# Filler rows of the routed experts written in two pieces, and the shared down projection done token block by token block

**Trace summary.** How to read it: one execution, slowest core, us unless ns; L and a number is a source line. 1 busy time by engine, 2 the same in 40 slices (tenths; PEclk the granted TensorE clock), 3 DMA queues, 4 the chain that set the end, 5 groups by cost and what they waited for, 6 DMA issues and landing times.

```text
span 1793.0 us, 42308 instructions
## 1 busy us (share of the span) xinstructions
PE 1671.0 (93%) x15050; PEld 1113.9 (62%) x15051; DVE 1142.6 (64%) x2492; ACT 856.4 (48%) x1473; POOL 598.4 (33%) x613
## 2 busy tenths in 40 slices
PE   1989999999989999998899999999799899899899
PEld 0556656666556677665565656666466566677566
DVE  6776675666556666655565556665577577676675
ACT  3444443444356565653343334443466455454664
POOL 0333322444202322123342324343244544342343
PEclk9999999999999999999999999999899999999999
DMA  7322223333311111001010123333332122121011
GB/s 276 93 73 70 71 71 102 109 111 110 71 36 24 24 35 23 1 1 37 34 48 30 41 69 112 109 111 92 67 60 35 35 59 55 46 65 38 13 35 48
DMA packets 88168, 113.77 MB, mean 63 GB/s; under 512 B 9104, under 2 KB 76208, under 8 KB 87408
## 3 DMA queue, kind: packets, MB, share of 16 engines
q1 hardware_dynamic: 66640, 68.15, 13.4%
q0 software_dynamic: 21408, 43.93, 8.8%
HBM read 64.14 MB, written 47.90 MB: 62 GB/s over the span
## 4 chain that ended last, share of the span: by engine, by line
PE 61%; DVE 4%; issue 2%; ACT 2%; POOL 1%; DMA 0%; another core or an unknown queue 0%; DVEq 0%; SPq 0%; ACTq 0%; POOLq 0%
PE ps L1587 11%; PE ps L1589 10%; PE ps L1588 10%; PE ps L1807 3%; PE ps L1808 3%; PE ps L1791 2%; PE ps L1792 2%; PE ps L1603 2%; PE ps L1905 2%; PE ps L2064 2%; PE ps L2034 2%; PE ps L2046 1%; PE ps L1910 1%; PE ps L1869 1%; PE ps L2001 1%
## 5 line engine op out<-in xcount | busy, mean ns | idle before, releaser
L666 POOL DMA_INDIRECT routed<-work x142 | 136.6, 962 | 234.4 <-DVE work L1346 229.3
L1587 PE MATMUL ps<-xt_hi,wsh 128*128 128x512 f16 x512 | 195.0, 381 | 17.7 <-DVE aqkv_lo L1033 13.3
L1588 PE MATMUL ps<-xt_lo,wsh 128*128 128x512 f16 x512 | 194.8, 380 | 0.0
L1589 PE MATMUL ps<-xt_hi,wsh 128*128 128x512 f16 x512 | 194.8, 380 | 0.0
L1588 PE MATMUL ps<-later_lo,work 128*128 x568 | 185.6, 327 | 0.0
L1589 PE MATMUL ps<-later_hi,work 128*128 x568 | 185.6, 327 | 0.0
L1587 PE MATMUL ps<-later_hi,work 128*128 x568 | 185.5, 327 | 0.0
L794 ACT ACTIVATE work<-ps 128x512 f32<-128x512 f32 x128 | 76.4, 597 | 192.0 <-PE ps L1589 187.7
L602 POOL TENSOR_TENSOR rstd<-mv,eps 128x4 f32<-128x4 f32 x49 | 16.0, 327 | 426.2 <-DVE mv L1071 412.3
L1243 DVE SCALAR_TENSOR_TENSOR work<-ps,work 128x512 f32<-128x512 f32 x128 | 88.3, 691 | 99.2 <-ACT work L794 84.1
L1587 PE MATMUL ps<-wsh,work 128*128 128x256 f16 x512 | 141.9, 277 | 2.7 <-ACT work L785 1.7
(11 more groups left out here) (258 smaller groups left out, 4286.0 us busy)
## 6 DMA issues: line engine op xcount, KB each, us to landing
work<-expert_x SPq DMA_DIRECT2D x142, 129.0 KB
yg<-in_w_later SPq DMA_DIRECT2D x16, 510.0 KB
yg<-routed SPq DMA_DIRECT2D x8, 512.0 KB, 3.7
yg<-routed POOLq DMA_DIRECT2D x8, 512.0 KB, 6.0
later_hi<-routed SPq DMA_DIRECT2D x8, 512.0 KB, 3.7
later_hi<-routed POOLq DMA_DIRECT2D x8, 512.0 KB, 6.1
values<-wsh SPq DMA_DIRECT2D x8, 512.0 KB, 3.5
later_hi<-values SPq DMA_DIRECT2D x16, 256.0 KB, 5.4
```

The source lines that it names most:

```text
L666: nc.gpsimd.indirect_dma_start(routed[:, :], bass.IndirectOffsetOnAxis(m.homes[:, i:i + 1], 0), m.t_y[:, i % 4, :], None).then_inc(s[f"til ...
L1587: nc.tensor.matmul(out_, a[0], b[0], start=start, stop=False)
L1588: nc.tensor.matmul(out_, a[0], b[1], start=False, stop=False)
L1589: return nc.tensor.matmul(out_, a[1], b[0], start=False, stop=stop)
```

**Old kernel.**

| what | value |
|---|---|
| median of 3 runs (lowest to highest) | 1795.92 us (1794.82 to 1796.77) |
| the profiled execution's own time | 1794.82 us |
| its span | 1793.0 us |
| TensorE matmul busy | 1671.0 us, 93% |
| VectorE busy | 1142.6 us, 64% |
| ScalarE busy | 856.4 us, 48% |
| GpSimd busy | 598.4 us, 33% |
| mean granted clock of TensorE | 0.985 |

**Task.**

```python
def _L0_ffn_ref(x, w12, w3, shared_w1, shared_w2, shared_w3, router_w, expert_bias):
    N_EXPERTS, TOP_K, D_MODEL, HIDDEN, ROUTED_H = 8, 2, 256, 1024, 256
    xf = x.reshape(-1, d)
    shared = jax.nn.silu(xf @ shared_w1.T) * (xf @ shared_w2.T) @ shared_w3.T
    scores = jax.nn.sigmoid(xf @ router_w.T)
    _, top_idx = jax.lax.top_k(scores + expert_bias, TOP_K)
    ...
    h12 = jnp.einsum('td,ehd->teh', xf, w12)
    h1, h2 = jnp.split(h12, 2, axis=-1)
    h = jax.nn.silu(h1) * h2 * gates[:, :, None]
    routed = jnp.einsum('teh,edh->td', h, w3)
    return (shared + routed).reshape(b, s, d)
...
x = x + 0.5 * _L0_ffn_ref(_layernorm(x), ...)
x = x + _L0_attn_ref(_layernorm(x), ...)
x = x + 0.5 * _L0_ffn_ref(_layernorm(x), ...)
x = x + 0.5 * _L1_ffn_ref(...)
x = x + _L1_attn_ref(...)
x = x + 0.5 * _L1_ffn_ref(...)
```

**Change tried.** In the filler rows the home column is written by a DMA of its own from a constant with one set of 128 rows for each of 15 fills, so 15 DMAs of 128 four-byte elements are added in each of the two sublayers. VectorE then copies the home column where it took the minimum with a constant; one memset on GpSimd goes. In the down projection of the shared network block 0 did units 0 to 5, then block 2 units 0 to 5, then units 6 and 7 of block 0 behind their waits, units 6 and 7 of block 2, and then block 1; later block 3. After the change it is block 0, block 1, then blocks 2 and 3; the work between the halves now stands ahead of block 2, and the work handed in as `between` ahead of block 1 or block 3 as before.

```diff
--- before.py
+++ after.py
@@ -36,7 +36,6 @@
 ROWS = NE * REGION + DUMP * P
 TOKENS = NSEQ * SEQ
 RW = D + 2
-HOMELESS = 1e6
 
 FF = 1024
 FU = FF // P
@@ -83,7 +82,7 @@
 
 CONST_COLS = {"ident": 128, "ones": 128, "causal": 128, "cumref": 128, "tri": NE * NE,
               "window": 64, "heads": 2, "heads_ws": 2, "rowsel": 1, "iota": TILES, "regions": NE,
-              "home": TOPK * NSEQ * TPS, "nowhere": TILES}
+              "home": TOPK * NSEQ * TPS, "nowhere": NE + DUMP}
 
 
 def const_at(name):
@@ -173,7 +172,7 @@
         TOK = slice(PAD, PAD + SEQ)
 
 
-        WORK = 44032
+        WORK = 44288
         work = sb("work", [P, WORK // 4])
 
         class Carve:
@@ -301,7 +300,7 @@
             m.base = r([NE])
             m.count, m.tiles, m.end, m.jump = (r([NE]) for _ in range(4))
             m.more = r([NE, NSEQ * TPS])
-            m.tile_x, m.zeros = r([4, RW]), r([RW])
+            m.tile_x, m.zeros = r([4, RW]), r([D + 1])
             m.homes = r([TILES], I32)
             m.xn = (xn, m.tile_x)
             m.over, m.sums = r([TILES, NE]), r([2, TILES])
@@ -415,7 +414,7 @@
             return m
 
         expert_x = nc.dram_tensor("expert_x", (ROWS, RW), F32, kind="Internal").ap()
-        routed = nc.dram_tensor("routed", (TOPK * TOKENS + TILES * P, D), F32, kind="Internal").ap()
+        routed = nc.dram_tensor("routed", (TOPK * TOKENS + (NE + DUMP) * P, D), F32, kind="Internal").ap()
         values = nc.dram_tensor("values", (SEQ + 2 * PAD, D), F32, kind="Internal")
 
         WXT = 4
@@ -516,10 +515,11 @@
 
                 s, m = S[n], ffn0_space()
                 G0, T0 = earlier(n) * NSEQ, earlier(n) * TILES
-                sp.wait_ge(s["zeros_set"], 2 + 2 * earlier(n))
+                sp.wait_ge(s["zeros_set"], 1 + earlier(n))
                 for d in range(DUMP):
                     at = NE * REGION + d * P
-                    sp.dma_start(expert_x[at:at + P, :], m.zeros).then_inc(s["zero_filled"], 16)
+                    sp.dma_start(expert_x[at:at + P, 0:D + 1], m.zeros).then_inc(s["zero_filled"], 16)
+                    sp.dma_start(expert_x[at:at + P, D + 1:RW], const("nowhere")[:, NE + d:NE + d + 1], allow_slow_non_contiguous=True).then_inc(s["zero_filled"], 16)
                 if not earlier(n):
                     staging_left(sp)
                     for c in range(NSEQ * LPS):
@@ -529,8 +529,9 @@
                 sp.wait_ge(s["tab_ready"], 1 + 3 * earlier(n))
                 for e in range(NE):
                     row = sp.value_load(m.table[0:1, 2 * TILES + e:2 * TILES + e + 1], min_val=0, max_val=ROWS - P)
-                    sp.dma_start(expert_x[ds(row, P), :], m.zeros).then_inc(s["zero_filled"], 16)
-                sp.wait_ge(s["zero_filled"], 16 * (DUMP + NE) * (1 + earlier(n)))
+                    sp.dma_start(expert_x[ds(row, P), 0:D + 1], m.zeros).then_inc(s["zero_filled"], 16)
+                    sp.dma_start(expert_x[ds(row, P), D + 1:RW], const("nowhere")[:, e:e + 1], allow_slow_non_contiguous=True).then_inc(s["zero_filled"], 16)
+                sp.wait_ge(s["zero_filled"], 32 * (DUMP + NE) * (1 + earlier(n)))
                 sp.wait_ge(s["tab_ready"], 3 * (1 + earlier(n)))
                 for r in range(TOPK):
                     sp.wait_ge(s[f"scattered{r}"], 16 * (NSEQ + G0) * TPS)
@@ -632,8 +633,7 @@
                 s, m = S[n], ffn0_space()
                 G0, T0 = earlier(n) * NSEQ, earlier(n) * TILES
                 work_left(n)
-                nc.gpsimd.memset(m.zeros[:, 0:D + 1], 0.0).then_inc(s["zeros_set"], 1)
-                nc.gpsimd.memset(m.zeros[:, D + 1:RW], HOMELESS).then_inc(s["zeros_set"], 1)
+                nc.gpsimd.memset(m.zeros, 0.0).then_inc(s["zeros_set"], 1)
 
                 def dispatch(g, u):
 
@@ -1322,7 +1322,7 @@
                 def step(i, b, u, has):
                     if has(0):
                         dve.wait_ge(s["tile_hi"], i + 1 + T0)
-                        nc.vector.tensor_tensor(m.homes[:, ds(i, 1)], m.tile_x[:, u, D + 1:RW], const("nowhere")[:, ds(i, 1)], ALU.min)
+                        nc.vector.tensor_scalar(m.homes[:, ds(i, 1)], m.tile_x[:, u, D + 1:RW], 0.0, None, ALU.add)
                         nc.vector.tensor_tensor(m.t_lo[:, u % 2], ps[:, u % 2, 0:KT * P].rearrange("p (k t) -> p k t", k=KT),
                                                 m.t_hi[:, u % 2], ALU.subtract).then_inc(s["tile_lo"], 1)
                     if has(1):
@@ -1648,29 +1648,19 @@
                                 ins = mm3(ps[:, b + half, :], w, xt(u, k), k == 0, k == KT - 1)
                         ins.then_inc(s["up_ready"], 1)
 
-                    def down_units(t, units):
-                        sl = slice(t * P, (t + 1) * P)
-                        for q in units:
-                            ins = mm3(ps[:, 6 + t // 2, (t % 2) * D:(t % 2 + 1) * D], (h[0][:, q, sl], h[1][:, q, sl]),
-                                      both(wsh3, slice(q * D, (q + 1) * D)), q == 0, q == SU - 1)
-                        return ins
-
-                    def down_first():
-                        pe.wait_ge(s["y_taken"], (g + G0) * 2 + 2)
-                        down_units(0, range(SU - 2))
-                        down_units(2, range(SU - 2))
-                        for q in range(SU - 2, SU):
-                            pe.wait_ge(s["h_hi_ready"], (g + G0) * SU + q + 1)
-                            pe.wait_ge(s["h_lo_ready"], (g + G0) * SU + q + 1 + PRODS)
-                            down_units(0, range(q, q + 1))
-                        down_units(2, range(SU - 2, SU))
-
                     def down(half, between=None):
-                        if half == 0:
-                            down_first()
-                        if between is not None:
-                            between()
-                        down_units(2 * half + 1, range(SU)).then_inc(s["y_ready"], 1)
+                        pe.wait_ge(s["y_taken"], (g + G0) * 2 + half + 1)
+                        for t in range(2 * half, 2 * half + 2):
+                            if t == 2 * half + 1 and between is not None:
+                                between()
+                            sl = slice(t * P, (t + 1) * P)
+                            for q in range(SU):
+                                if t == 0 and q >= SU - 2:
+                                    pe.wait_ge(s["h_hi_ready"], (g + G0) * SU + q + 1)
+                                    pe.wait_ge(s["h_lo_ready"], (g + G0) * SU + q + 1 + PRODS)
+                                ins = mm3(ps[:, 6 + half, (t % 2) * D:(t % 2 + 1) * D], (h[0][:, q, sl], h[1][:, q, sl]),
+                                          both(wsh3, slice(q * D, (q + 1) * D)), q == 0, q == SU - 1)
+                        ins.then_inc(s["y_ready"], 1)
 
                     for q in range(SU):
                         up(q)
@@ -2148,7 +2138,7 @@
         "iota": np.broadcast_to(np.arange(TILES)[None], (P, TILES)),
         "regions": np.broadcast_to(np.arange(NE)[None] * REGION, (P, NE)),
         "home": np.arange(TOPK * NSEQ * TPS)[None] * P + p,
-        "nowhere": TOPK * TOKENS + np.arange(TILES)[None] * P + p,
+        "nowhere": TOPK * TOKENS + np.arange(NE + DUMP)[None] * P + p,
     }
     return np.concatenate([np.asarray(c[n], np.float32) for n in CONST_COLS], 1)
```

**Effect.** New time over old: 1.0104, so slower.

| | before | after |
|---|---|---|
| median (lowest to highest) | 1795.37 us (1794.74 to 1796.77, 4 runs) | 1814.82 us (1810.92 to 1815.32, 4 runs) |
| ratio, 95% interval | | 1.0104 (1.0087 to 1.0120) |
| profiled execution: own time, span | 1794.82, 1793.0 us | 1819.44, 1817.6 us |
| mean granted clock of TensorE | 0.985 | 0.980 |
| TensorE matmul busy | 1671.0 us | 1682.3 us |

The kernel is 1.04% slower, about +19 us; +10 us was forecast. The profiled execution of the kernel after is 4.6 us above its median, so what it shows adds up to +24.6 us of span. The same kernel was profiled once more later, in an execution of 1811.08 us, 16.2 us of span more than the kernel before; it stands in the last column.

A forecast was written before the change was run, and what follows sets the result against it. TensorE, busy for 93% of the span, was taken to bound both sublayers. Plain bodies 5.6, last 1.6, first -2.8, second 2 and sequence 6 3.6 summed to +10 us, so 1806 us, allowed 1799 to 1813.

The forecast's parts named there:

- small writes: SyncE's filling: some 3 us longer, but SyncE sits 6.6 us afterwards until the scatters land, so nothing was expected.
- The stall in a plain body: Down projection, units 6 and 7: TensorE waits about 0.7 us for VectorE's low parts; eight bodies give 5.6 us.
- the forecast's rival: Waits behind the down projection absorb stalls, earlier routing saves its waits: about 1791 us; chance of over 0.2% faster 0.05.
- The first body: Sequence 0: router 2.6 us earlier shortens the mask wait, less a 1.2 us stall: -1.4 us each, -2.8 in all.
- The second body: Sequence 1: transposes reached earlier but not fed earlier, so about 1 us lost each time, 2 in all.
- Sequence 6: Down projection: tile 0's landing fixed, 24 matmuls now behind it hide only tile 1's wait: +1.8 us, 3.6 in all.
- VectorE's copy instead of a minimum: Expert tiles: the 128x1 minimum turned copy should count for nothing, as TensorE sets the pace.
- The last bodies: Last body of each sublayer: the stall at units 6 and 7 costs about 1.6 us for the two.

**Why the direction was right and the size was not.**

The forecast was 1806 us, +10 us, with a range up to 1813; the kernel took 1814.8, +19 us, ratio 1.0104 (1.0087 to 1.0120). The main cause is the order of the shared down projection: put alone into the kernel before, it cost a factor of 1.0060 (1.0041 to 1.0079), about 11 us. The filler rows in two pieces, alone, cost a factor of 1.0015 (1.0003 to 1.0027), about 3 us. What remains up to 19 us is within the intervals of these three ratios, or a cost of both together; that was not settled.

Two steps of the forecast failed above all. It counted every matmul behind the longer wait for the first tile of routed rows (tile 0) at full clock, and it put the added small writes at nothing. The sizes below are from one profiled execution, the slowest of ten (1819.4 us), and from a second one of the same kernel (1811.1 us); where the two differ, both are given.

**The stall in a plain body (one sequence of the shared network, here 2 to 5): right.** The forecast said that TensorE reaches unit 7 of the first token block after 21 matmuls instead of 39, 0.7 us before its low part is there. The trace of the kernel after shows gaps of 0.31 and 0.57 us where steps are 0.11, which is 0.66 us, and sequences 2 to 5 grew by 2.6 us in each sublayer (2.8 forecast). So the forecast's rival, waits behind the down projection that absorb the stalls, falls. With the old order put back in those sequences alone the distances between their down projections shrank by 3.1 us in all, and the kernel was 3.6 us faster in the median, though the intervals of the two ratios overlap.

**The first body (sequence 0): the wait goes, but the gain was over-sized.** The forecast took 1.4 us off in each sublayer: 2.6 us for the router moved up, less a stall of 1.2. Two sizes in that were wrong. In the first sublayer the wait for the mask that could be saved was only 1.87 us, not 2.6, and the stall measured 1.7 us, not 1.2. That leaves about nothing, and the body did come out even, within 0.1 us, in the second profile and with the new order alone, at a clock of 1.00; in the slower profile, at a granted clock of 0.84 over its first 11 us, it lost 1.1 us. In the second sublayer the wait had been 3.13 us, and the body gained 1.6 us.

**The second body: 1.0 us forecast, 1.4 measured**, in both sublayers and both profiles. TensorE waits 0.4 us for ScalarE's high part of unit 6 and 0.6 for VectorE's low part of unit 7, and still 0.8 and 0.4 us for the transposed rows.

**Sequence 6, which runs the first two tiles inside its down projection: the clock was left out, and this is the biggest miss in the slower profile.** The forecast took tile 0's landing as fixed and allowed 1.8 us for reaching it 24 matmuls early. It measured 5.9 us in the first sublayer and 2.9 in the second; in the second profile it measured 4.1 and 0.2, with the new order alone 2.7 and 2.9, and with the fills in two pieces alone 0.5 and -0.6. Two things were left out:

- Tile 0's rows come later. The wait for them was 1.03 us before and 4.75 after. Of the 3.7 us more, 1.5 is that the rows came later by 9.1 us while the body had started 7.7 us later; the rest is the order.
- A wait that long can cost again afterwards. TensorE issued nothing for 4.7 us and then ran at a granted clock of 0.53 for 6.4 us: its 24 matmuls of block 2 came 0.21 us apart instead of 0.11, 2.5 us more for those alone. By the Trainium skill, "TensorE: Matmul & The Clock Gate", Part 1, the clock falls to half for an idle engine and activity releases it; the trace agrees here, with 1.00 ahead of the wait and 0.53 behind it. It is not so after every such wait: in the second profile one of 3.39 us was followed by 1.00.

How much of the miss is clock can be estimated. Over the 25 us from the start of this down projection the granted clock was 1.00 and 0.93 before, 0.86 and 0.86 after, and 0.93 and 1.00 in the second profile. Counting 25 us times what is missing to 1.00 as lost, the stretch costs 1.1 to 2.4 us at full clock in all four cases, close to the 1.8 forecast. The rest is low clock, and no run shows what decides how much of it an execution gets.

With sequence 6 alone put back to the old order, the wait at tile 0 was 0.40 us in the first sublayer, the clock behind it 1.00, and the stretch came to -0.6 us against the kernel before instead of +5.9; in the second sublayer the wait was 1.66 us, the clock 0.72 and the stretch +0.8 us instead of +2.9.

The scatter between executions goes with the clock too. Ten executions of the kernel after in all ran from 1808.8 us at a mean granted clock of 0.986 to 1819.4 at 0.980. By an estimate, a mean lower by 0.006 over 1813 us is 10.9 us of full-speed time, and the times differ by 10.6. That they go together is all it shows: longer waits could be what lowers the clock.

**The small writes: wrong.** The forecast put them at nothing, because SyncE, which issues the fills, waited 6.6 us for the scatters behind them and would need 3 us more. Two steps of that failed.

- Behind the routing table eight fills became eight pairs and took from 273.6 to 288.0 us, 14.4 us where they had taken 8.8: 5.6 more, not 3. SyncE's wait for the scatters absorbed nearly all of it, 2.2 us are left in the first sublayer and 1.4 in the second; but in the second the fills landed last, 0.7 us behind the scatters. With the fills in two pieces alone, tile 0's waits grew by 0.5 and 0.8 us. By the Trainium skill, "DMA: Bandwidth & Descriptors", Specifications, writes under 512 bytes make the DMA engine read, modify and write; here packets under 512 bytes rose from 9104 to 13424, but no run shows what each one cost.
- The forecast looked only at the fills behind the routing table. Seven more pairs stand at the very start of the sublayer, in the first one ahead of the later weights in the same queue. The first load of those was issued at 49.24 us instead of 45.57; ScalarE, which works in order, waited 2.52 us for it ahead of a Silu, and the down projection of sequence 0 started 2.5 us late (1.9 in the second profile). With the seven column writes moved behind that load, the wait was gone and the start 0.7 us late.

**VectorE's copy instead of a minimum: right.** 151 ns a tile against 160, off the path, since TensorE sets the pace of the tiles.

**The last bodies: 0.8 us forecast, 1.4 and 3.1 measured, 0.2 and 0.2 in the second profile.** Half 0 is finished 24 matmuls earlier, but the normalization that the transposes wait for hangs on GpSimd's inverse root by then: VectorE waited 0.74 us for it, and TensorE's wait for the rows rose from 2.26 to 3.01 us. In the second sublayer the granted clock over this stretch was 0.83 against 0.90 besides; in the second profile it was 1.00.

**Still open:** the kernel before was profiled once, and in all seven profiles of the other kernels the three sublayers behind, which the change doesn't touch, took 1.7 to 5.1 us longer than in it, 3.4 with the new fills alone and 5.1 with the new order alone. Bodies there take either 15.65 or 16.05 us; the kernel before had the short ones, the kernel with the new fills alone the long ones, and no experiment asked why. So up to that much of each measured loss may be no effect of the two parts where they act.

**What to carry to other kernels.**

When work is reordered in front of a wait, count the matmuls that cover each wait, and then look at what else is reached earlier: the costliest place in the slower profile was not the wait in view but a DMA load whose landing did not move forward with the matmuls, and a wait of several us there can be paid a second time in low clock. Before writing off added DMAs as hidden, list every place where the queue issues them and what stands behind them in the same queue, the first load of weights as much as the last fill.

**What the runs showed of the hardware.**

- Waits of 4.75, 4.12, 3.72 and 2.56 us without a matmul were each followed by a stretch at a granted clock of 0.53, 0.73, 0.60 and 0.63, but one of 3.39 us by 1.00. After waits of 2.01, 1.55 and 0.40 us it was 1.00, but after one of 1.66 us, and after one of 1.18 in the kernel before, it was 0.72. So the length of the one wait does not tell what it costs in clock, and the same kernel lost different amounts in two executions.
- A DMA of 128 four-byte elements takes as much of SyncE's time as one of 128 rows of 1028 bytes: 0.33 to 0.37 us each among the fills behind the routing table, but for one of 1.07. The pair of them repeats every 1.9 us where one fill repeated every 1.2.
